# A gated cross-attention block with four expert layers: late stages on 14 tiles of 128 tokens, and a new order for routing and weight pieces

## The chip, the cores and the metric

The kernel runs on one NeuronCore of a Trainium2 chip. Its time is the device time in microseconds (us), the median of several executions. A NeuronCore has five engines that run side by side: TensorE (PE, with its weight loads as PEld), VectorE (DVE), ScalarE (ACT), GpSimd (POOL) and SyncE (SP), which here only issues transfers. Semaphores order them.

## The reference, cut to what matters

```python
# x: 32 x 56 tokens of 128 features; ctx: 32 x 1500 x 128
x = x + tanh(g_xattn) * xattn(layernorm(x), ctx)   # attention, then a feed-forward of 512
x = x + tanh(g_ffn) * moe(layernorm(x))            # four expert layers
# one expert layer: 4 experts, 128 -> 512 -> 128, 2 of 4 chosen per token
logits = x @ rw + rb; probs = softmax(logits); vals, idx = top_k(probs, 2)
xhat = (x - mean) * rsqrt(var + eps); xe = xhat * g + b       # g, b per expert
y = gelu(xe @ w1 + b1) @ w2 + b2                              # every expert, every token
x = sum_e comb_e * (x + y_e)                                  # comb: normalised vals
```

All four experts are computed for every token, so the matrix work doesn't depend on the routing.

## The kernel before, in words

There are B = 32 batches of 56 queries, TOK = 1792 tokens in all. They lie as 16 tiles (TILES) of TP = 112 tokens, two batches each. Four tiles are one of four chunks (CHUNKS) of CW = 448 tokens; in the late stages a chunk is called a group.

- **Attention.** `sequence(b, par)` on each engine does one batch: TensorE key and value projections, maxima, scores and weighted sums; VectorE `maximum` (L950) over pairs of banks and then `shift` (L957, L959); ScalarE exponentials and copies; GpSimd the split of the context `t` into two 16-bit parts (`t_high`, `t_low`) and copies. SP loads `t` two batches ahead (`load_t`). GpSimd adds a bias row to the residual in `residual_bias` (L460), for chunks 0 and 1 in batches 0 and 1, for 2 and 3 in the last two.
- **After the batches** VectorE runs `output_bias` for the four layers: three instructions each (L1085 to L1087) that split the second bias of the experts into 16-bit parts. Then follows the feed-forward in f32 (`dense_rows`, `dense_out`, `dense_tokens`), chunk by chunk, with third and outer norm.
- **Expert layers.** For layer l, group g and expert e, a unit is `hidden` (four banks of 448 columns, three 16-bit matmuls each: 12), ScalarE's `gelu` and 16-bit copy (L848, L843), VectorE's low part (L1189), and `output`: for each tile one matmul with the bias row and 12 with `h` as weights (112 columns) and 128 columns of w2 streaming, then `accumulate` on VectorE (L1209). TensorE does `hidden` of a unit, then `output` of the one before.
- **Routing.** While group g is worked on, the next layer's routing of group g - 1 is prepared: VectorE `e_statistics`, GpSimd `normalise_e` (L536 to L554, which writes `z_grp`), TensorE `transposes_e` (L1646) at e == 3, ScalarE and VectorE `split_xt`, TensorE `logits`, VectorE `compare_experts` and `rank_experts`, GpSimd `gaps`, ScalarE `gate`, GpSimd `weigh_experts`. GpSimd copies the group with L623 and raises `y_saved`; the last accumulation of the following group waits for that.
- **Weight pieces.** GpSimd also splits the next layer's weights in eight pieces (`split_piece`, L476 to L478), four of w1 and four of w2, placed by the tuple `cuts`: pieces cuts[0] to cuts[1] before `weigh_experts`, those up to cuts[2] behind it. In layer 0 each engine has a list of its own for what happens at which group and expert; in the others the pattern repeats.

The order on each engine is the order in which the code is written; nothing else schedules. All matmuls outside the transposes go through the helper at L1291, so a row with that line is told apart by its tiles and shapes: an output matmul reads `128*112 128x128 f16`, a hidden one `128*128 128x448 f16`.

## Time and profile before

| | |
|---|---|
| median of 3 executions | 886.83 us (886.21 to 890.31) |
| the profiled execution | 889.77 us, span of its instructions 888.0 us |
| TensorE busy | 850.6 us, 96% |
| VectorE, ScalarE, GpSimd busy | 649.7, 590.2, 582.2 us |
| mean granted clock of TensorE | 0.989 of full speed |

The span goes from the first to the last instruction. Busy time is the union of an engine's instructions; matmuls overlap, so a busy TensorE need not be at its peak. Attention takes the first 480 us or so, the feed-forward lasts until 517 us, and the four expert layers fill the rest.

### The profile page before, as it was taken

To read this page: it belongs to the slowest core of one execution; us is meant where nothing else is said; L and a number is where in the kernel's file an instruction comes from. 1 tells how busy PE (TensorE), PEld (TensorE's weight loads), DVE (VectorE), ACT (ScalarE), POOL (GpSimd) and SP (SyncE) were. 2 spreads that over 40 slices of the span, in tenths; PEclk is the share of its full clock that TensorE was granted. 3 is DMA by queue.
4 is the path that set the end of the run, shared out by engine and by line. 5 is a ranking of instruction groups with operands and counts; after the bars stand their busy time and mean duration, and the time that the engine had idled before them with its cause. 6 is when DMAs were issued, how large, how long until landed. Compare 5 with 4: busy or idle time off the path is not lost.

```text
span 888.0 us, 36779 instructions
## 1 busy us (share of the span) xinstructions
PE 850.6 (96%) x16188; PEld 629.5 (71%) x16188; DVE 649.7 (73%) x1383; ACT 590.2 (66%) x984; POOL 582.2 (66%) x878
## 2 busy tenths in 40 slices
PE   4899999999999999999998998999999999999997
PEld 3567767677776777677776455877787878788876
DVE  6556666676675766666667687798898988897775
ACT  3555665667655676666665686767677767777775
POOL 7647756757557566575679377789987878786100
PEclk9899999999999999999999998999999999999999
DMA  8111122121221211212101100001101010000000
GB/s 303 35 38 49 62 73 68 42 73 39 73 73 38 73 52 59 73 44 68 38 4 56 42 2 1 1 3 49 49 2 49 7 44 2 1 1 1 13 11 22
DMA packets 10359, 38.44 MB, mean 43 GB/s; under 512 B 1112, under 2 KB 4824, under 8 KB 9184
## 3 DMA queue, kind: packets, MB, share of 16 engines
q1 hardware_dynamic: 9776, 35.39, 11.8%
q8 instruction: 122, 2.00, 0.9%
q10 hardware_dynamic: 432, 0.81, 0.3%
q14 instruction: 29, 0.24, 0.1%
HBM read 35.28 MB, written 0.92 MB: 41 GB/s over the span
## 4 chain that ended last, share of the span: by engine, by line
PE 74%; DVE 12%; POOL 8%; ACT 2%; issue 2%; DMA 1%; POOLq 0%; DVEq 0%; ACTq 0%
PE psum L1291 62%; PE psum L1398 7%; DVE part_max L950 4%; PE psum L1375 3%; DVE q_region L1189 2%; POOL z_grp L554 2%; POOL q_region L478 1%; POOL w_raw L477 1%; POOL e_scale L547 1%; DVE neg L957 1%; DVE y_tm L1209 1%; DMA x_tm<-in_x 1%; DVE neg_max L955 1%; ACT q_region L848 1%; DVE stats L911 1%
## 5 line engine op out<-in xcount | busy, mean ns | idle before, releaser
L950 DVE TENSOR_REDUCE part_max<-psum 112x2 f32<-112x1000 f32 x192 | 230.4, 1200 | 132.2 <-PE psum L1291 132.2
L1189 DVE TENSOR_TENSOR q_region<-q_region 128x448 f16<-128x448 f32 x256 | 173.0, 712 | 40.6 <-ACT q_region L843 39.2
L848 ACT ACTIVATE q_region<-psum,b_fold 128x448 f32<-128x448 f32 x256 | 157.0, 639 | 62.9 <-PE psum L1291 58.5
L422 POOL TENSOR_TENSOR q_region<-q_region,ones 128x500 f16<-128x500 f32 x96 | 97.8, 1019 | 145.8 <-ACT q_region L661 145.8
L728 ACT ACTIVATE q_region<-psum 125x1792 f32<-125x1792 f32 x96 | 159.6, 1663 | 47.9 <-PE psum L1291 47.9
L1291 PE MATMUL psum<-q_region 128*112 128x128 f16 (+2 forms) x1920 | 168.3, 246 | 0.0
L1291 PEld LDWEIGHTS psum<-q_region 128*112 128x112 f16 (+1 forms) x1920 | 128.3, 124 | 31.5 <-POOL q_region L478 0.8
L843 ACT CAST q_region<-q_region 128x448 f16<-128x448 f32 x256 | 139.3, 575 | 0.0
L1291 PEld LDWEIGHTS psum<-q,q_region 32*125 32x125 f32 x3072 | 106.0, 185 | 0.2
L1291 PE MATMUL psum<-q,q_region 32*125 32x112 f32 x3072 | 105.3, 269 | 0.0
L1398 PE MATMUL psum<-q_region 125*32 125x56 f32 x6144 | 102.8, 215 | 1.3 <-issue 1.3
L1398 PEld LDWEIGHTS psum<-q_region 125*32 125x32 f32 x6144 | 83.6, 110 | 26.5 <-issue 23.5
L661 ACT ACTIVATE q_region<-psum 128x500 f32<-128x500 f32 x96 | 56.6, 589 | 65.6 <-PE psum L1291 65.6
L416 POOL TENSOR_TENSOR t_lo<-t,t_hi 128x1500 f16<-128x1500 f32 x32 | 97.2, 3038 | 2.6
L1291 PE MATMUL psum<-w_hi,q_region 128*112 128x128 f16 x1024 | 96.6, 219 | 0.0
L667 ACT ACTIVATE q_region<-psum 125x512 f32<-125x512 f32 x96 | 57.1, 595 | 58.2 <-PE psum L1291 58.2
L1291 PEld LDWEIGHTS psum<-w_hi,q_region 128*112 128x112 f16 x1024 | 93.8, 130 | 1.2 <-issue 0.2
L1291 PE MATMUL psum<-w_lo,q_region 128*112 128x128 f16 x512 | 92.5, 219 | 0.0
L1291 PE MATMUL psum<-q_region,q 32*112 32x500 f16 x384 | 77.7, 401 | 3.4 <-DVE part_max L950 2.3
L1291 PE MATMUL psum<-kv_hi,t_hi 128*125 128x128 f16 x384 | 78.5, 236 | 0.0
L1291 PE MATMUL psum<-kv_lo,t_hi 128*125 128x128 f16 x384 | 72.8, 221 | 0.0
L1291 PE MATMUL psum<-kv_hi,t_lo 128*125 128x128 f16 x384 | 72.7, 222 | 0.0
(185 smaller groups left out, 1624.4 us busy)
## 6 DMA issues: line engine op xcount, KB each, us to landing
t<-in_ctx_t SPq DMA_DIRECT2D x32, 750.0 KB, 4.4
w_raw<-in_w SPq DMA_DIRECT2D x8, 1024.0 KB, 5.6
x_tm<-in_x SPq DMA_DIRECT2D x4, 224.0 KB, 6.6
out<-x_tm SPq DMA_DIRECT2D x4, 224.0 KB, 2.5
squares_s<-in_squares ACTq DMA_DIRECT2D x1, 576.0 KB, 4.9
dense_s<-in_dense SPq DMA_DIRECT2D x1, 512.0 KB, 10.9
rows_s<-in_rows ACTq DMA_DIRECT2D x1, 201.0 KB, 7.5
b_raw<-in_b SPq DMA_DIRECT2D x8, 2.0 KB
```

The source lines that it names most:

```text
L416: T(t_lo[par][:, :], t32[par][:, :], t_hi[par][:, :], sub).then_inc(t_split, 1)
L422: T(k16[par][:, keys], k32[par][:, keys], ones32[:, 0:1].to_broadcast([P, KW]), mul).then_inc(k16_done, 1)
L661: nc.scalar.activation(k32[par][:, r * KW:(r + 1) * KW], bank[K_BANKS[r]][:, 0:KW], ACT.Copy, scale=1.0 / WS).then_inc(k_done, 1)
L667: nc.scalar.activation(v_own[par][0:KP, GT * g:GT * (g + 1), :, 0:HD], bank[V_BANKS[g]][0:KP, :].rearrange("p (t h w) -> p t h w", t=GT, h ...
L728: nc.scalar.activation(probs[ring][0:KP, :, :], psum[0:KP, 0:STRIPS, 0:QW], ACT.Exp).then_inc(prob_done, 1)
L843: nc.scalar.copy(h_hi[par][:, q, :], h32[par][:, q, :]).then_inc(hhi_done, 1)
L848: nc.scalar.activation(h32[par][:, q, :], bank[q][:, 0:CW], ACT.Gelu, scale=1.0 / WS, bias=b1_fold[l % 2][:, k:k + 1]).then_inc(gelu_done, 1)
L950: V.tensor_reduce(out=part_max[0:PAIR, st:st + 2, r], in_=psum[0:PAIR, 5:7, 0:KW], axis=AX.X, op=ALU.max).then_inc(max_read, 1)
L1189: V.tensor_tensor(h_lo[par][:, q, :], h32[par][:, q, :], h_hi[par][:, q, :], sub).then_inc(hlo_done, 1)
L1291: return nc.tensor.matmul(dst, lhs, rhs, start=start, stop=stop)
L1375: nc.tensor.matmul(bank[st][0:KP, 0:QW].rearrange("p (t n) -> p t n", t=GT), scale_h[rows, 0:KP], shift16[par][rows, None, :].to_broadcast ...
L1398: last = nc.tensor.matmul(bank[4][st * SR:(st + 1) * SR, half * NQ:(half + 1) * NQ], v_own[par][0:KP, t, 2 * st + half, :], probs[ring][0: ...
```

## The change

The feed-forward and expert stages no longer use the tiles of 112 tokens. They see the same 1792 tokens as 14 tiles of 128, in four groups of NT = 4, 3, 3 and 4 tiles, so 512, 384, 384 and 512 tokens. The hidden stage streams as many columns as the group has tokens; the output stage has weights of 128 columns and runs once per tile. The layout in SBUF moves with it. As the residual is held by rows, x is loaded a second time in tiles of 128, behind the fourth input norm in SP's order, and `residual_bias` waits for it, now in batches 4 and 5 in place of 0 and 1.

In layer 0 the routing of the groups is moved: transposes of groups 2 and 3 and of the first routing of layer 1 come one unit later or more on all engines, and GpSimd does two pieces of the next layer's weights among the first routings. `cuts` changes: in later layers groups 0 to 3 get 3, 1, 1 and 3 pieces in place of 2 each. The fold of b1 (`fold_b1_rows`, `fold_b1_columns`) moves by an expert, its columns to bank 7, and its wait to the next group. `output_bias` of layer l is done behind batch 3 + l. In the feed-forward `dense_rows(2, 3)` comes before `asked_features` and `dense_out(2)` before the rows of the last group. The `Fori` loops of the expert groups are written out.

```diff
...
 CHUNKS = TOK // CW
 CT = CW // TP
+NT = (4, 3, 3, 4)
+T0 = (0, 4, 7, 10, 14)
+GW = max(NT) * P
...
+        def late_tiles(c):
+
+            return slice(T0[c], T0[c + 1])
+
+        def late_cols(c):
+
+            return slice(T0[c] * P, T0[c + 1] * P)
+
+        def norm_tiles(k, c):
+
+            if k in (LN_THREE, LN_OUTER):
+                return slice(0, P), late_tiles(c), NT[c]
+            return slice(0, TP), slice(CT * c, CT * (c + 1)), CT
+
         def tiles_of(bank_i):
...
+            sp.wait_ge(normed[LN_IN], CHUNKS)
+            sp.dma_start(x_tm[:, 0:T0[-1], :], x.rearrange("(t p) c -> p t c", p=P)).then_inc(x_again, 16)
+
             def load_t(b, par):
...
                 if c == 0:
                     pool.wait_ge(rows_gated, 1)
-                    pool.wait_ge(normed[LN_IN], CHUNKS)
-                T(x_tm[0:TP, chunk(c), :], x_tm[0:TP, chunk(c), :], b3_row[0:TP, None, :].to_broadcast([TP, CT, P]), add).then_inc(x_biased, 1)
+                    pool.wait_ge(x_again, 16)
+                T(x_tm[:, late_tiles(c), :], x_tm[:, late_tiles(c), :], b3_row[:, None, :].to_broadcast([P, NT[c], P]), add).then_inc(x_biased, 1)
 
...
                     query_copy(b + 2, par)
-                    if b < 2:
-                        residual_bias(b)
+                    if 4 <= b < 6:
+                        residual_bias(b - 4)
                 else:
...
@@ -593,9 +611,12 @@
             scale(LN_OUTER, 1)
             scale(LN_THREE, 3)
             gaps(0)
+            split_ready(1)
+            split_piece(1, 0)
             weigh_experts(0, 0)
             first_routing(1)
             scale(LN_OUTER, 2)
+            split_piece(1, 1)
             first_routing(2)
             gaps(1)
...
                 if l == 0 and g == 0:
                     return
                 if l == 0:
-                    cuts = (None, (0, 0, 2), (2, 2, 4), (4, 5, 8))[g]
+                    cuts = (None, (2, 3, 3), (3, 4, 5), (5, 7, 8))[g]
                 else:
-                    cuts = 2 * g, 2 * g + 1, 2 * g + 2
-                if r is not None:
+                    cuts = ((0, 1, 3), (3, 4, 4), (4, 5, 5), (5, 6, 8))[g]
+                if l and r is not None:
                     gaps(r[0])
                 if f is not None:
-                    normalise_e(f[0], f[1], lambda i: y_grp[0:TP, i, :])
-
-                    TS(y_tm[0:TP, chunk(f[2]), :], y_grp[0:TP], ones32[0:TP, 0:1], 1.0, mul, mul).then_inc(y_saved, 1)
+                    normalise_e(f[0], f[1], lambda i: y_grp[:, i, :])
+
+                    TS(y_tm[:, late_tiles(f[2]), :], y_grp[:, 0:NT[f[2]]], ones32[:, 0:1], 1.0, mul, mul).then_inc(y_saved, 1)
+                if not l:
+                    gaps(r[0])
                 if l < LAYERS - 1:
-                    if g == (0 if l else 1):
+                    if l and g == 0:
                         split_ready(l + 1)
                     pieces(l, cuts[0], cuts[1])
                 if r is not None:
...
                 if more:
                     shift(b + 1, 1 - par)
+                if 3 <= b < 3 + LAYERS:
+                    output_bias(b - 3)
 
             def output_bias(l):
...
                     if c == 0:
                         pe.wait_ge(w_loaded, 16)
-                    pe.wait_ge(x2_tr_evac, c + 1)
+                    pe.wait_ge(x2_tr_evac, (2, 2, 3, 4)[c])
                 if k == 4:
...
             dense_rows(2, 1)
             dense_tokens(1)
             dense_rows(2, 2)
+            dense_rows(2, 3)
             asked_features(CHUNKS - 1, LAST_BANK)
-            dense_rows(2, 3)
-            dense_rows(3, 0)
-            dense_rows(3, 1)
             dense_out(2)
-            dense_rows(3, 2)
-            dense_rows(3, 3)
+            for q in range(FT):
+                dense_rows(3, q)
             dense_tokens(2)
             dense_out(3)
...
                 pe.wait_ge(hlo_done, u * FT + FT)
                 if not (is_int(u) and u < 2):
                     pe.wait_ge(acc_done, u - 1)
-                for i in range(CT):
-                    dst, toks = bank[4 + par][0:TP, i * P:(i + 1) * P], slice(i * TP, (i + 1) * TP)
-                    mm(dst, ones_h[:, :], b2_parts[l][:, e * P:(e + 1) * P], True, False)
+                for i in range(NT[g]):
+                    dst, toks = bank[4 + par][:, i * P:(i + 1) * P], slice(i * P, (i + 1) * P)
+                    mm(dst, ones_w[:, :], b2_parts[l][:, e * P:(e + 1) * P], True, False)
                     for q in range(FT):
...
                     hidden(l, g, e)
                     third, fourth = l == 0 and is_int(g, 2), l == 0 and is_int(g, 3)
-                    if second and e == 2:
+                    if second and e == 3:
                         logits(2, 0, 2)
-                    if third and e == 1:
+                    if third and e == 2:
                         logits(CHUNKS - 1, 0, CHUNKS - 1)
-                        transposes_e(CHUNKS, 0)
-                    if third and e == 3:
-                        logits(*p)
-                    if is_int(g, 0) and l < LAYERS - 1 and e == 3:
+                    if fourth and e == 1:
+                        logits(CHUNKS, 1, 0)
+                    if (start and e == 3) or (0 < l < LAYERS - 1 and g == 1 and e == 2):
 
                         pe.wait_ge(b1_done, l + 2)
                     if start and e == 3:
@@ -1756,25 +1782,32 @@
                         output(l - 1 if is_int(g, 0) else l, CHUNKS - 1 if is_int(g, 0) else g - 1, EXPERTS - 1)
                     if start and e == 2:
                         transposes_e(1, 1)
-                    if second and e == 0:
+                    if second and e == 1:
                         transposes_e(2, 2)
-                    if second and e == 2:
+                    if third and e == 0:
                         transposes_e(CHUNKS - 1, CHUNKS - 1)
+                    if third and e == 2:
+                        transposes_e(CHUNKS, 0)
                     if fourth and e == 0:
                         transposes_e(p[0], p[2])
+                    if l and g == 0 and l < LAYERS - 1:
+                        if e == 1:
+                            pe.wait_ge(xtlo_done, p[0] + 1)
+                            fold_b1_rows(l + 1, 6)
+                        if e == 3:
+                            pe.wait_ge(lg_ready, p[0] + 1)
+                            fold_b1_columns(l + 1, 7)
+                    if start and e == 0:
+                        pe.wait_ge(lg_ready, 1)
+                        fold_b1_rows(1, 7)
+                    if start and e == 1:
+                        fold_b1_columns(1, 7)
                     if e == 3 and f is not None and not (l == 0 and g < 3):
                         transposes_e(f[0], f[2])
-                    if is_int(g, 0) and l < LAYERS - 1:
-                        if e == (1 if l else 0):
-                            if l:
-                                pe.wait_ge(xtlo_done, p[0] + 1)
-                            else:
-                                pe.wait_ge(lg_ready, 1)
-                            fold_b1_rows(l + 1, 6 if l else 7)
-                        if e == (2 if l else 1):
-                            fold_b1_columns(l + 1, 6 if l else 7, TP * CT if l else 256)
-
-            expert_groups(pe, group)
+
+            for l in range(LAYERS):
+                for g in range(CHUNKS):
+                    group(l, g)
             output(LAYERS - 1, CHUNKS - 1, EXPERTS - 1)
 
...
```

ScalarE's and VectorE's lists for layer 0 (`split_xt`, `gate`, `compare_experts`, `rank_experts`, `e_statistics`) follow these places, and every tile loop runs over NT tiles and 128 rows.

## Rows read from the trace of the kernel before

**Rows 1.** The page: the span and the engines' busy time.
```profile
span 888.0 us, 36779 instructions
...
PE 850.6 (96%) x16188; PEld 629.5 (71%) x16188; DVE 649.7 (73%) x1383; ACT 590.2 (66%) x984; POOL 582.2 (66%) x878
...
L422 POOL TENSOR_TENSOR q_region<-q_region,ones 128x500 f16<-128x500 f32 x96 | 97.8, 1019 | 145.8 <-ACT q_region L661 145.8
```

**Rows 2.** Windows: length; busy us (instructions) by engine; granted clock; DMA share, GB/s.
```profile
546.00:553.00 7.00, 4.09 (x19) 2.15 (x17) 3.82 (x14) 1.56 (x5) 5.94 (x13) 0.66 0.01 2
...
616.00:705.40 89.40, 88.95 (x1104) 70.41 (x1103) 80.38 (x187) 67.42 (x136) 77.83 (x142) 1.00 0.08 25
705.40:794.70 89.30, 89.12 (x1106) 70.59 (x1105) 78.81 (x187) 67.42 (x136) 71.73 (x133) 1.00 0.04 13
```

**Rows 3.** Timeline of PE, one unit: start, length, instruction, count.
```profile
640.23 2.44 PE L1291 MATMUL psum<-q_region 128*128 128x448 f16 x12
642.50 0.22 PE L1291 MATMUL psum<-b_parts,ones_w 128*112 128x128 f16 x1
...
643.22 0.22 PE L1291 MATMUL psum<-b_parts,ones_w 128*112 128x128 f16 x1
```

**Rows 4.** Timelines of PE and DVE, first expert layer; in brackets idle, releaser.
```profile
516.98 0.54 PE L1291 MATMUL psum<-q_region,w_hi 128*128 128x448 f16 x2
...
534.71 0.60 PE L1646 MATMUL psum<-ident,z_grp 112*128 112x112 f32 x4 [1.52 <-POOL z_grp L554]
...
549.19 1.01 PE L1646 MATMUL psum<-ident,z_grp 112*128 112x112 f32 x4 [2.91 <-POOL z_grp L554]
...
554.48 0.31 PE L1291 MATMUL psum<-b_parts,ones_w 128*112 128x128 f16 x1
...
576.48 1.13 DVE L1209 SCALAR_TENSOR_TENSOR y_grp<-psum,comb_s,y_tm 112x128 f32<-112x128 f32 x4 [1.10 <-POOL y_tm L623]
...
616.08 1.11 PE L1291 MATMUL psum<-q_region 128*128 128x448 f16 x5
```

**Rows 5.** Timeline of DVE: a first maximum, and one output_bias.
```profile
106.40 1.20 DVE L950 TENSOR_REDUCE part_max<-psum 112x2 f32<-112x1000 f32 x1 [1.88 <-PE psum L1291]
...
478.75 0.36 DVE L1085 TENSOR_SCALAR b_raw<-b_raw 128x512 f32<-128x512 f32 x1
...
480.44 0.97 DVE L1087 TENSOR_TENSOR b_parts<-b_raw,b_parts 1x512 f16<-1x512 f32 x1
```

**Rows 6.** Value tiles on PE, and loads by form (busy, mean ns).
```profile
98.98 0.22 PE L1291 MATMUL psum<-kv_hi,t_lo 128*125 128x128 f16 x1
...
99.50 0.22 PE L1291 MATMUL psum<-kv_hi,t_lo 128*125 128x128 f16 x1
...
L1291 PEld LDWEIGHTS psum<-kv_hi,t_lo 128*125 128x125 f16 x384 | 53.1, 138 | 0.0
...
L1291 PEld LDWEIGHTS psum<-q_region 128*128 128x128 f16 x384 | 36.5, 98 | 30.1 <-POOL q_region L478 0.8
```

**Rows 7.** Timelines of POOL and PE in expert layers 0 and 1.
```profile
596.98 0.69 POOL L476 TENSOR_SCALAR q_region<-w_raw,moe_columns_s 128x512 f16<-128x512 f32 x1
...
598.78 1.41 POOL L478 TENSOR_TENSOR q_region<-w_raw,q_region 128x512 f16<-128x512 f32 x1
...
648.68 0.21 POOL L536 TENSOR_TENSOR m_sum<-e_stats_s 112x4 f32<-112x4 f32 x1 [1.08 <-DVE e_stats_s L1113]
...
654.07 3.06 POOL L554 TENSOR_SCALAR z_grp<-y_grp,e_scale,e_shift 112x128 f32<-112x128 f32 x4
...
661.54 0.55 PE L1646 MATMUL psum<-ident,z_grp 112*128 112x112 f32 x4
```

**Rows 8.** Fourth input norm, first use of t for batch 2, t's loads.
```profile
27.28 1.65 ACT L648 ACTIVATE y_tm<-x_tm,ln_shift,ln_scale 112x128 f32<-112x128 f32 x4
...
52.43 0.19 POOL L410 TENSOR_TENSOR t_gate<-ones 128x1 f32<-128x1 f32 x1
...
t<-in_ctx_t SPq DMA_DIRECT2D x32, 750.0 KB, 4.4
```

273 lines of the change are left out of this document (138 added, 135 removed).

## The prediction

> **What bounds the kernel now.** The page and its windows come first [rows 1, 2]. TensorE is busy 96% of the span, and in the two whole expert layers shown it is busy for 88.95 of 89.40 us and 89.12 of 89.30 us, all at the 2.4 GHz level (1.00). VectorE (80.38), ScalarE (67.42) and GpSimd (77.83) have less work in the same 89.4 us, but not much less: GpSimd has 11.6 us to spare in that layer, VectorE 9.0.
>
> The timeline of TensorE then says what its time goes to [rows 3]. The hidden stage of one expert and one group of 448 tokens is 12 matmuls in 642.50 - 640.23 = 2.27 us, 189 ns each. The output stage is, for each tile of 112 tokens, one bias matmul and 12 others in 643.22 - 642.50 = 0.72 us, so 55.5 ns each; over many tiles I read 55.7. This is the issue pace; the 0.22 us of a row is a latency. An output matmul streams 128 columns of the second weight however many tokens its tile holds.
>
> Third, the first expert layer is different: TensorE waits there for others [rows 4]. It runs from 516.98 to 616.08, 99.1 us against 89.4 for the next. The reader should see the idle times in brackets, 1.52 and 2.91 us, both until GpSimd's z_grp. From the second of them on, one transposition and one hidden stage last from 549.19 to 554.48, 5.29 us, where about 0.4 + 2.27 = 2.7 is usual: the window 546 to 553 has a granted clock of 0.66 [rows 2], a part of it at 1.2 GHz. That costs 2.6 us. These three and some smaller waits are about 9 of the 9.7 us between the layers.
>
> Last, the attention batches. Their path passes through VectorE's maxima; what matters here is that VectorE idles 1.88 us between the cast of the shift and the first maximum of the next batch [rows 5].
>
> **The change part by part.**
>
> *Output matmuls.* Before: 16 tiles x 13 x 4 experts x 4 layers = 3328. After: 14 x 13 x 16 = 2912. 416 fewer at 55.7 ns are -23.2 us, 5.8 per layer, if the pace stays. The hidden stage has the same 1792 tokens: 12 matmuls of 512 and of 384 columns cost on average what 12 of 448 do: 0.
>
> *The pace with 128 columns of weights.* The trace has no full load in front of a 128-column matmul. Below: 55.7 stays, as 53.3 ns is what 128 columns take at 2.4 GHz. Above: value tiles, whose loads have 125 columns, go at (99.50 - 98.98) / 9 = 57.8 ns [rows 6], 2.1 more than with 112; carried on, I estimate 59 at 128, +3.3 x 2912 = +9.6 us. But 16-bit loads of a full 128 columns last 98 ns, those of 125 columns 138 [rows 6]: the full load is the shorter one. I take 55.7.
>
> The Trainium skill (TensorE: Matmul & The Clock Gate, "LDWEIGHTS (loading the stationary operand)") says that a load's time grows with its columns, columns / 1.2 ns. If that set the pace, 14 loads of 107 ns would equal 16 of 93, and the sum would lose its -23.2. The pace of 55.7, far under 93, speaks against it. The same page ("Weight-path perf modes") says that loads of exactly 128 columns in a type other than FP32 are read faster; the trace agrees with its 98 ns.
>
> *Logits and transposes.* 192 logit matmuls become 168. They are no slower than the 55.7 of the others: -1.3, and with the shorter full loads perhaps more. The transposes move the same tokens: 0. I take -2 (0 to -4).
>
> *ScalarE, VectorE.* A three-tile unit (one expert, 384 tokens) needs of TensorE 12 x 162 ns (189 x 384/448) + 39 x 55.7 = 4.12 us. ScalarE's 67.42 us over 16 units are 4.2 each at 448 tokens and, by columns, 3.6 at 384. VectorE loses eight accumulated tiles of 1.13 / 4 = 0.28 [rows 4] and keeps about 78 us. The new layer is 89.4 - 5.8 - 0.5 = 83.1. Both stay hidden: 0. Without that cover the excess of either would be paid in full.
>
> *GpSimd in layers 1 and 2.* 77.83 us per layer lose two of 16 tiles of z_grp (3.06 / 4 each [rows 7]): 76.3 of 83.1. The deadline is the transposition at e == 3. In the group from 640.23 the normalising starts at 648.68 and ends at 657.13, 4.4 us before 661.54 [rows 7]. In a three-tile group I get +16.2 for the result and +17.7 for the deadline: 1.5 us of slack. The new cuts give such a group one weight piece and a four-tile group three; a piece is 3.2 us (596.98 to 600.19 [rows 7]), which just fits. I take +1 over both layers (0 to +4).
>
> *Layer 0.* I walked the new order with these durations. Piece 0 now stands ahead of the second routing, 3.2 us in 1.6 of idle time, and one tile less is normalised (-0.8): z_grp comes 0.8 later, TensorE 0.9 later too (a hidden stage of 512 is 2.59 us), so the wait of 1.52 stays. The transposition of group 2 is asked for one unit later: 2.91 and the slow clock behind it go. Late next is ScalarE, which stands at the gate and the outer norm of group 3 behind the same GpSimd (2 to 3 us), and then VectorE, whose last accumulation of group 1 waits for the copy after the normalising: at 576.48 before [rows 4], and at 576 in my walk, since that normalising can only start when its own output is there. From there the shorter units win, and layer 1 starts at 609.7 instead of 616.1: 6.4, what the matmuls above already hold. Extra: 0. Bounds: -9 if every wait goes, +5.8 if GpSimd's chain keeps layer 0 as long as it is.
>
> *Bias rows.* output_bias ran after the last batch and now follows the cast of batches 3 to 6. One took 478.75 to 481.41, 2.7 us, beside a busy GpSimd [rows 5]; the idle time there is 1.88, and TensorE takes up the next maxima when VectorE's first is done. So 0 to 1.2 per batch: +2.4 (0 to +4.8). At its old place VectorE is not on the path: 0.
>
> *x again.* The reload of 896 KB waits on SP for the fourth input norm, which ends at 28.9 [rows 8]; behind it in SP's order is the load of t for batch 2, wanted at 52.43 [rows 8]. By 4.4 us for 750 KB both have landed at about 40. At 16 us for the reload it still is in time: 0 (to +3 if slower). residual_bias in batches 4 and 5 meets a GpSimd that waits for ScalarE (145.8 us in all at L422 [rows 1]): 0.
>
> *Dense stage, fold of b1.* The same tokens in f32 and the same instructions at other places, two of which were short waits: 0 (-1 to +1).
>
> Sum: -23.2 - 2 + 1 + 2.4 = -21.8. The profiled execution took 889.77 us with a span of 888.0; it becomes 868.0. It was 2.9 above the median of 886.83; the same step from the median gives **865 us**.
>
> **The rivals.**
>
> 1. *Full-width loads slow the pace* to 59 ns: +9.6, 875 us. For it: 57.8 at 125 columns. Against: 98 ns. Chance 0.12. As an outright limit by columns the gain goes: -2 + 1 + 2.4 leave 888 us; the 55.7 is against it. Chance 0.03.
> 2. *GpSimd becomes the bound* of layers 0 to 2: 76.3 us of work and some 7 to 10 of waits between its own steps. Only layer 3, which splits no weights, gains its 5.8: 886.8 - 5.8 - 0.5 + 2.4 = 883 us. For it: it idles only 1.08 us at 648.68. Against: it fitted in 89.4 with pieces evenly cut, and the cuts follow the tiles now. Chance 0.08.
> 3. *Layer 0 loses its waits altogether*: 865 - 9 = 856 us. For it: every transposition is asked for later, two pieces are done early. Against: the wait at 576.48. Chance 0.14.
> 4. *Slower than before*: in three-tile groups the transposes come before z_grp, TensorE waits some 3 us and falls to 1.2 GHz behind, as at 549.19. One such place costs 2.9 + 2.6 = 5.5 us. There are eight three-tile groups; from four on (22 us) the gain is gone, with all eight the time is 865 + 44 = 909 us. For it: a slack of 1.5 us. Against: the wait of 1.52 had no such sequel. Chance 0.04.
>
> **How the numbers follow.** The forecast has the rest, 0.59. Low end: rival 3 and a little more, 855. High end: 865 + 5.8 (layer 0 gains nothing) + 2.4 (bias rows) + 3 (GpSimd) = 876, which also holds rival 1. Outside are rivals 2 and 4 and the limit by columns, 0.15. Faster by over 0.5% (4.4 us, what a measurement of this kernel can tell from none): 0.59 + 0.12 + 0.14 and half of rival 2, which lies at that edge, 0.89; within: the other half and the limit by columns, 0.07; slower: 0.04.
>
> **What would show it.** Right: 2912 output matmuls with thirteen in 0.72 us; layers 1 and 2 in about 83 us with TensorE busy throughout; layer 0 about 93; 16-bit loads of 98 ns in the output stage; 0.6 us more in each of batches 3 to 6. Wrong: a pace of 58 or more; TensorE waiting for z_grp in three-tile groups; a granted clock below 1.00 between 560 and 860; attention longer by more than 5 us.

## The result and the profile after

| | before | after |
|---|---|---|
| median, in one comparison | 888.47 us (886.21 to 890.31, 4 runs) | 864.10 us (861.06 to 865.93, 4 runs) |
| profiled execution | 889.77 us, span 888.0 | 864.9 us, span 863.1 |
| ratio | | 0.9734, 95% interval 0.9710 to 0.9758 |

The forecast was 865 us with a range of 855 to 876. The total came out, in part by luck: where the time went shows that terms behind it were off in both directions and cancelled. The median of before is high in this comparison: 9 to 17 executions in each of the later ones gave 886.7 to 887.4 us.

The page of the changed kernel, beside [rows 1]: the span, the busy times, the weight loads of 128 columns, and the reload of x.

```profile
span 863.1 us, 35657 instructions
...
PE 819.4 (95%) x15738; PEld 598.6 (69%) x15738; DVE 630.4 (73%) x1335; ACT 588.9 (68%) x980; POOL 569.7 (66%) x870
...
L1317 PEld LDWEIGHTS psum<-q_region 128*128 128x128 f16 x1728 | 115.2, 98 | 32.3 <-issue 0.8
...
x_tm<-in_x SPq DMA_DIRECT2D x1, 896.0 KB, 5.2
```

The 1728 weight loads of this form take 98 ns on average; before, only 384 had it [rows 6]. TensorE has 450 matmuls fewer: 416 of the output stage, 24 logits and 10 transposes.

Here are windows of the changed kernel, one for each expert layer (columns as in [rows 2]). The fifth is a stretch of layer 0 that matters below.

```profile
516.18:612.35 96.17, 84.09 (x962) 62.74 (x959) 76.68 (x219) 72.57 (x152) 74.00 (x166) 0.95 0.04 13
612.35:694.69 82.34, 81.74 (x995) 62.97 (x993) 75.30 (x177) 67.56 (x136) 71.74 (x137) 1.00 0.08 27
694.69:776.25 81.56, 81.56 (x994) 63.03 (x992) 74.06 (x177) 67.46 (x136) 69.41 (x131) 1.00 0.05 15
776.25:863.10 86.85, 81.18 (x999) 63.28 (x996) 65.94 (x162) 66.32 (x133) 22.50 (x49) 0.99 0.04 12
572.00:586.00 14.00, 7.22 (x65) 6.18 (x64) 9.23 (x21) 4.21 (x11) 11.87 (x31) 0.63 0.00 0
```

The reader is to subtract. Layer by layer, from the first hidden matmul of one to that of the next: before 99.1 (516.98 to 616.08 [rows 4]), 89.7, 89.4 and 92.9 to the end (the layers start at 705.73 and 795.10); after 96.2, 82.3, 81.6, 86.9. That makes -2.9, -7.3, -7.8 and -6.0: 24.1 of the 24.9 us of the span. The other 0.8 lie ahead of 516. The start, up to the first cast of the shift, is 2.2 us shorter. The batches, from the first to the last of these casts, are 1.5 longer. The feed-forward, from the last cast to the first expert matmul, is the same (43.9 us in both).

Next comes a part of one unit of layer 1 on TensorE, beside [rows 3], then the logits of a four-tile group:

```profile
640.38 0.22 PE L1317 MATMUL psum<-b_parts,ones_w 128*128 128x128 f16 x1
640.44 0.83 PE L1317 MATMUL psum<-q_region 128*128 128x128 f16 x12
641.11 0.22 PE L1317 MATMUL psum<-b_parts,ones_w 128*128 128x128 f16 x1
...
648.69 0.17 PE L1317 MATMUL psum<-rw_hi,q_region 128*128 128x4 f16 x1
...
648.97 0.16 PE L1317 MATMUL psum<-rw_hi,q_region 128*128 128x4 f16 x1
```

A tile of thirteen matmuls takes 641.11 - 640.38 = 0.73 us with 128 columns of weights, as it took 0.72 with 112. The twelve logits start within 0.28 us, 25 ns apart. The same stage of the kernel before, which was not shown:

```profile
629.80 0.17 PE L1291 MATMUL psum<-rw_hi,q_region 128*112 128x4 f16 x1
...
630.34 0.19 PE L1291 MATMUL psum<-rw_hi,q_region 128*112 128x4 f16 x1
```

There the twelve start within 0.54 us, 49 ns apart. That a logit would need only half the time was nowhere in the forecast.

Now layer 0, where the forecast was wrong: layer 1 was to start at 609.7, and it starts at 612.35. These are timelines of GpSimd, VectorE and TensorE in the changed kernel:

```profile
565.76 0.44 POOL L553 TENSOR_TENSOR m_sum<-e_stats_s 128x4 f32<-128x4 f32 x1 [6.29 <-DVE e_stats_s L1141]
...
572.69 0.69 POOL L644 TENSOR_SCALAR y_tm<-y_grp,ones 128x512 f32<-128x512 f32 x1
...
574.57 0.69 POOL L492 TENSOR_SCALAR q_region<-w_raw,moe_columns_s 128x512 f16<-128x512 f32 x1
...
576.69 1.33 POOL L494 TENSOR_TENSOR q_region<-w_raw,q_region 128x512 f16<-128x512 f32 x1
...
565.60 1.95 DVE L1220 TENSOR_TENSOR q_region<-q_region 128x384 f16<-128x384 f32 x4
573.48 0.87 DVE L1236 SCALAR_TENSOR_TENSOR y_grp<-psum,comb_s,y_tm 128x128 f32<-128x128 f32 x3 [5.93 <-POOL y_tm L644]
...
574.98 3.46 DVE L1220 TENSOR_TENSOR q_region<-q_region 128x384 f16<-128x384 f32 x4
578.36 0.68 DVE L1146 TENSOR_TENSOR q_region<-psum,q_region 128x512 f16<-128x512 f32 x1
...
579.10 0.19 PE L1317 MATMUL psum<-rw_hi,q_region 128*128 128x4 f16 x1 [6.78 <-DVE q_region L1146]
...
579.44 0.27 PE L1317 MATMUL psum<-b_parts,ones_w 128*128 128x128 f16 x1
...
583.55 0.85 PE L1675 MATMUL psum<-ident,z_grp 128*128 128x128 f32 x3
```

Read it backwards. TensorE idles 6.78 us for the logits of group 3, whose low part VectorE writes at 578.36. VectorE came late because its last accumulation of group 1 waited 5.93 us for GpSimd's copy. GpSimd made the copy late because it had stood idle for 6.29 us until the statistics of group 0, which the change moved from the third to the fourth expert of group 1.

Another part of this wait has a second cause. Ahead of the low part for the logits VectorE computes the four low parts of the unit (L1220). They took 3.46 us at 574.98, where four as large took 1.95 at 565.60. GpSimd split a weight piece beside them, from 574.57 to 578.02. By these rows about 1.5 of the 6.78 us belong to that piece, which the new `cuts` put there.

Behind the wait the output stage of 39 matmuls runs from 579.44 to 583.44, 4.00 us from its first start to its last, where the same stage takes 2.12 elsewhere: the granted clock of 0.63 in the window from 572 to 586 is a part of it at 1.2 GHz. So of the waits of 1.52 and 2.91 us [rows 4], the first stayed (1.66 us at 534.29) and the second went, with its slow clock. A longer one, with a slow clock of its own, came 30 us later.

### The profile page after: what moved, and what is told of

Read it like the earlier page. It is cut to its first block, busy times and chain, and to the rows that moved or that the text cites. A ratio compares the mean times of both kernels' runs of the same rounds, so it can differ in the third digit from the quotient of the medians.

```text
span 863.1 us, 35657 instructions
## 1 busy us (share of the span) xinstructions
PE 819.4 (95%) x15738; PEld 598.6 (69%) x15738; DVE 630.4 (73%) x1335; ACT 588.9 (68%) x980; POOL 569.7 (66%) x870
## 4 chain that ended last, share of the span: by engine, by line
PE 75%; DVE 15%; POOL 4%; ACT 3%; issue 2%; DMA 1%; DVEq 0%; POOLq 0%; ACTq 0%
PE psum L1317 63%; PE psum L1424 7%; DVE part_max L978 5%; PE psum L1401 3%; DVE q_region L1220 2%; ACT q_region L872 1%; ACT q_region L867 1%; POOL z_grp L571 1%; DVE neg L985 1%; DVE stats L939 1%; DMA x_tm<-in_x 1%; DVE neg_max L983 1%; PE psum L1675 1%; DVE b_parts L1116 1%; PE psum L1332 0%
## 5 line engine op out<-in xcount | busy, mean ns | idle before, releaser
L438 POOL TENSOR_TENSOR q_region<-q_region,ones 128x500 f16<-128x500 f32 x96 | 100.1, 1043 | 144.3 <-ACT q_region L685 144.3
L1220 DVE TENSOR_TENSOR q_region<-q_region 128x512 f16<-128x512 f32 (+1 forms) x256 | 167.8, 695 | 33.7 <-ACT q_region L867 32.5
L872 ACT ACTIVATE q_region<-psum,b_fold 128x512 f32<-128x512 f32 (+1 forms) x256 | 157.4, 641 | 45.5 <-PE psum L1317 41.3
L1317 PE MATMUL psum<-q_region 128*128 128x128 f16 (+2 forms) x1728 | 156.4, 249 | 0.0
L867 ACT CAST q_region<-q_region 128x512 f16<-128x512 f32 (+1 forms) x256 | 138.9, 573 | 0.0
L1317 PEld LDWEIGHTS psum<-q_region 128*128 128x128 f16 x1728 | 115.2, 98 | 32.3 <-issue 0.8
L1317 PE MATMUL psum<-w_hi,q_region 128*128 128x128 f16 x896 | 86.7, 222 | 0.0
L1317 PE MATMUL psum<-w_lo,q_region 128*128 128x128 f16 x448 | 82.4, 222 | 0.0
L1317 PEld LDWEIGHTS psum<-w_hi,q_region 128*128 128x128 f16 x896 | 74.7, 99 | 1.7
```

The lines of the kernel that those rows point to most:

```text
L438: T(k16[par][:, keys], k32[par][:, keys], ones32[:, 0:1].to_broadcast([P, KW]), mul).then_inc(k16_done, 1)
L867: nc.scalar.copy(h_hi[par][:, q, 0:n], h32[par][:, q, 0:n]).then_inc(hhi_done, 1)
L872: nc.scalar.activation(h32[par][:, q, 0:n], bank[q][:, 0:n], ACT.Gelu, scale=1.0 / WS, bias=b1_fold[l % 2][:, k:k + 1]).then_inc(gelu_done, 1)
L1220: V.tensor_tensor(h_lo[par][:, q, 0:n], h32[par][:, q, 0:n], h_hi[par][:, q, 0:n], sub).then_inc(hlo_done, 1)
L1317: return nc.tensor.matmul(dst, lhs, rhs, start=start, stop=stop)
```

## The experiments

All times of whole kernels below are medians; ratios are to the kernel before in the same comparison. The lengths of layers, batches and waits come from the one profiled execution of each run.

### Bias rows behind the last batch, after the gather

```diff
-                if 3 <= b < 3 + LAYERS:
-                    output_bias(b - 3)
...
             gather_sums(B - 1)
             invert_sums(B - 1)
+            for l in range(LAYERS):
+                output_bias(l)
```

> The changed kernel with one edit undone: the four output_bias calls stand after the last attention batch again. In the changed kernel's trace the cast of the shift comes every 13.82 us in batches 3 to 6 and every 13.37 us in the others, so the four batches hold 4 x 0.45 = 1.8 us more. Theory (the bias rows stand on the attention path): all batches 13.37 us, 1.8 us less in all, 862.3 us against 864.1. Rival (VectorE's work before the feed-forward stage was on the path too): at the tail they cost 4 x 2.7 us beside other work, and part of it comes back: the feed-forward stage starts later by more than the batches won, and the time is the same or up to 2 us longer.

869.39 us, ratio 0.9799 (0.9773 to 0.9825): 5.3 us slower than the changed kernel, on the rival's side and further than the rival's 2 us. The batches won 1.6 us, and from the last cast to the first expert matmul it took 50.5 us instead of 43.9. Here are VectorE's timeline and a row of TensorE's:

```profile
490.84 0.68 DVE L1115 TENSOR_TENSOR b_parts<-b_raw,b_parts 1x512 f16<-1x512 f32 x1
491.55 0.75 DVE L1064 SCALAR_TENSOR_TENSOR f_t<-psum,columns_s,f_t 128x512 f32<-128x512 f32 x1
...
492.36 0.66 PE L1587 MATMUL psum<-ident,f_t 128*128 128x128 f32 x4 [3.04 <-DVE f_t L1064]
```

The second row is the first residual of the feed-forward, the head of that stage, and it stands right behind the last bias row. TensorE waits 3.04 us for it. A part of the 6.6 us is clock: from the last cast to the first expert matmul the granted clock is 0.90, against 0.96 in the changed kernel. This was not the old place, though: before the change the bias rows stood ahead of the last gather of the sums.

### Bias rows at their old place

```diff
+            for l in range(LAYERS):
+                output_bias(l)
             gather_sums(B - 1)
             invert_sums(B - 1)
```

> The changed kernel with the bias rows exactly where they stood before the change: after the last attention batch, ahead of the last gather of the sums (the run that had them behind that gather put them ahead of the first residual of the dense stage and lost 6.6 us there while the batches won 1.8). Theory (at the old place they delay the last gather: in the kernel before it came at 489.88, in the changed kernel at 485.67; but GpSimd's division of the last batch follows and other work is late too): the batches win 1.8 us and the time from the last cast to the feed-forward stage grows by 1 to 4 us, so the total is 0 to 2 us longer than 864.1. Rival (the forecast: at the old place they cost nothing): 1.8 us shorter, 862.3. Rival (they are on the path in full): 5 us longer, 869.

863.85 us, ratio 0.9730 (0.9702 to 0.9758); the changed kernel has 0.9734. The medians can't tell them apart. In the profile the batches take 422.90 us from the first to the last cast instead of 424.52 (-1.6), as in every run with the rows out of the batches. The feed-forward takes 44.2 us instead of 43.9, but this difference is not resolved: with the rows at the old place it is 44.2, 43.7 and 45.0 in the three runs that have it so (the other two are the last two runs below), and with the rows in the batches it is 43.3 to 43.9 in eight runs and 46.3 in one. So the rows cost 1.6 us or a little more in the batches, as I forecast, and 0 to some 1.5 us at the old place. Behind the last gather they cost 6.6.

### Statistics of group 0 early

```diff
-                    if second and e == 3:
+                    if second and e == 2:
                         e_statistics(f[0], lambda i: y_grp[:, i, :])
```

> The changed kernel with one line moved: VectorE takes the routing statistics of group 0 for layer 1 behind the third expert of group 1 (e == 2, where it stood before the change) and not behind the fourth. In the changed kernel's trace GpSimd idles 6.29 us until these statistics come at 565.76; its normalising and its copy of y_grp follow until 573.4, VectorE's last accumulation of group 1 waits 5.93 us for that copy, ScalarE 3.67 us for the gate, and TensorE idles 7.1 us from 571.99 to 579.10 and then runs at 1.2 GHz until about 585. Theory (the late statistics are the head of this chain): GpSimd starts about 5 us earlier, but its z_grp still waits for the transposition of group 3 (end 565.96), so the copy lands at about 569.5: 3.9 us earlier. TensorE's wait shrinks from 7.1 to about 3 us, and some of the 2 to 3 us of slow clock goes: 858 us (856 to 860.5). Rival (TensorE's order: logits of group 3 stand ahead of an output stage): wait and slow clock stay as they are, 864. Rival (work only shifts: ScalarE or GpSimd is the bound of layer 0): the start of layer 1 stays at 612 within 1 us, 863 to 864.

861.06 us, ratio 0.9699 (0.9673 to 0.9726). Windows of layer 0, and TensorE's logits of group 3:

```profile
517.97:608.58 90.61, 82.68 (x962) 61.62 (x959) 76.45 (x219) 72.49 (x152) 74.51 (x166) 0.98 0.04 14
```
```profile
576.74 0.19 PE L1317 MATMUL psum<-rw_hi,q_region 128*128 128x4 f16 x1 [2.62 <-DVE q_region L1146]
```

The wait fell from 6.78 to 2.62 us and layer 0 from 96.2 to 90.6 us. So one line takes 5.6 us off layer 0, and the mechanism of the theory stands. Its range for the total, 856 to 860.5 us, was missed by half a microsecond: the median fell by 3.0 us only. In the profiled execution the span fell by 3.8 us, as a start 1.4 us longer and batches 0.4 us longer took back the rest.

### The copy ahead of the normalising

```diff
-                    normalise_e(f[0], f[1], lambda i: y_grp[:, i, :])
-
-                    TS(y_tm[:, late_tiles(f[2]), :], y_grp[:, 0:NT[f[2]]], ones32[:, 0:1], 1.0, mul, mul).then_inc(y_saved, 1)
+                    if not l:
+                        pool.wait_ge(e_stats, f[0] + 1)
+                        TS(y_tm[:, late_tiles(f[2]), :], y_grp[:, 0:NT[f[2]]], ones32[:, 0:1], 1.0, mul, mul).then_inc(y_saved, 1)
+                        pool.wait_ge(y_saved, CHUNKS * (l if g else l - 1) + f[2] + 2)
+                        normalise_e(f[0], f[1], lambda i: y_tm[:, T0[f[2]] + i, :])
+                    else:
...
```

> The changed kernel with GpSimd's copy of y_grp to y_tm ahead of the normalising in layer 0, which then reads y_tm; the statistics stay late. This takes the normalising out of VectorE's way alone: y_saved comes at about 566.5 instead of 573.4. ScalarE's gate of group 2 stays behind the normalising (574.6). Theory (VectorE's wait for the copy holds TensorE): the logits of group 3 go at about 572.5 instead of 579.1, then TensorE waits 1 to 3 us for ScalarE behind the gate: 859 us (857 to 861). Rival (the gate of group 2 holds it as much as the copy does): wait moves to the hidden stage behind and keeps its length, 863 to 864.

861.77 us, ratio 0.9712 (0.9685 to 0.9739). This lies between theory and rival: TensorE waits 4.42 us instead of 6.78, and layer 0 takes 92.5, 3.6 less. (The feed-forward of this profiled execution took 46.3 us, 2.4 more than in the changed kernel with the same code, at a granted clock of 0.89 instead of 0.96. Compare the layer and not the span.) VectorE shows why:

```profile
575.69 0.68 DVE L1146 BATCH_NORM_STATS2 e_stats_s<-y_grp 128x6 f32<-128x128 f32 x3 [4.81 <-POOL z_grp L571]
```

The wait for the copy is gone, and the very next instruction waits for the same GpSimd: new statistics may not overwrite the old ones until the normalising has read them. I had not listed that.

### Both, and both with the next statistics later

The second of the two also moves the statistics of group 1 for layer 1 behind `split_xt(3)`:

```diff
-                        elif not second:
+                        elif not second and not third:
                             e_statistics(f[0], lambda i: y_grp[:, i, :])
...
+                    if third and e == 1:
+                        e_statistics(f[0], lambda i: y_grp[:, i, :])
```

> Both edits of the last two runs together: group 0's statistics early, and GpSimd's copy of y_grp ahead of the normalising in layer 0. With the early statistics alone TensorE still waits 2.95 us for the logits of group 3, behind the copy that waits for z_grp; with the copy alone VectorE's wait only moved on to the next statistics, which wait for the end of the normalising (575.69). Theory (the two waits are in one chain through e_normed): VectorE's last accumulation of group 1 no longer waits, but the statistics behind it wait for z_grp until about 570.5, and TensorE waits 1 to 2 us instead of 2.95: layer 0 in 89 to 90 us against 90.6, 859.5 us. Rival: the time is that of the early statistics alone, 861.

> The same two edits, and VectorE takes the next statistics (of group 1 for layer 1) one unit later, behind the split of group 3's features, so that nothing between it and the logits of group 3 waits for GpSimd. Theory: no wait of TensorE over 0.5 us after 560; layer 0 in about 88 us, 90.6 less 2.95 and the rest of the slow clock: 858 us. Rival (ScalarE's gate of group 2, which waits for GpSimd, or GpSimd's own 43 us of work in 54 is the next bound): TensorE waits 1 to 3 us at the hidden stage behind or at the next transposes, 860 to 861.

Both edits: 855.43 us, ratio 0.9646 (0.9623 to 0.9670), better than theory and rival. With the statistics later: 856.81, 0.9660 (0.9633 to 0.9688), no different. The windows of layer 0 and of the place of the old wait, and TensorE there, with both edits:

```profile
516.20:602.57 86.37, 81.27 (x961) 60.15 (x958) 74.22 (x218) 72.54 (x152) 74.33 (x166) 1.00 0.04 14
571.00:583.00 12.00, 11.48 (x134) 8.37 (x133) 9.02 (x27) 9.77 (x22) 10.60 (x26) 1.00 0.02 5
```
```profile
571.97 0.33 PE L1322 MATMUL psum<-q_region,w_lo 128*128 128x384 f16 x1
572.24 0.18 PE L1322 MATMUL psum<-rw_hi,q_region 128*128 128x4 f16 x1
```

The logits follow the hidden stage without a wait, the granted clock is 1.00, and layer 0 has shrunk by 9.8 us against the changed kernel. The two edits alone took off 5.6 and 3.6 us, so they nearly add. With both, VectorE's low parts are also done ahead of GpSimd's weight piece and take 1.95 us instead of 3.46. Of the two, the place of the statistics is what the change had moved; the copy stood behind the normalising before the change too, so its 3.6 us are a new gain. The prediction's bound for a layer 0 without any wait, 9 us under its own 92.7, is 83.7 us and was not reached.

### The output stage with as many matmuls as before

```diff
-                for i in range(NT[g]):
+                for i in (*range(NT[g]), *range(NT[g] - 3)):
```

in `output`: the first tile of a four-tile group is computed twice, which makes 16 tiles again.

> The changed kernel with the first tile of each four-tile group's output stage computed twice into the same place: again 16 tiles of 13 matmuls per expert and layer, 416 matmuls more, all with 128 columns of weights, and everything else (elementwise widths, groups, logits) as after the change. The output is the same. Theory (the gain is the number of matmuls at the issue pace): 416 x 55.7 ns = 23.2 us more, 887.3 us; layers 1 and 2 at 5.8 us more each, 88.1. Rival (a part of the gain came from fewer and larger elementwise operations or from logits): layers 1 and 2 still take 5.8 more, but the total is clearly under 888 because layer 0 hides some of it in its waits: 883 to 886.

883.06 us, ratio 0.9949 (0.9930 to 0.9968), 19 us more than the changed kernel and at the rival's lower end. These are the windows of layer 0 and layer 2:

```profile
516.96:613.68 96.72, 87.61 (x1052) 67.31 (x1049) 77.65 (x220) 72.51 (x152) 75.48 (x168) 0.96 0.04 13
701.06:788.44 87.38, 87.38 (x1098) 68.87 (x1096) 75.54 (x177) 67.42 (x136) 68.97 (x131) 1.00 0.04 14
```

Layer 2 takes 87.38 instead of 81.56: +5.82 for 104 matmuls, 56.0 ns each, about the price of the forecast. Layer 0 takes 96.72 instead of 96.17: +0.55 for as many. So in layer 0 of the changed kernel TensorE can do these 5.8 us of work for 0.55, because the chain through GpSimd sets its length. By the same reading, taking such work away there wins as little; that half was not tried alone.

### 112 columns of weights

```diff
-                        mm(dst, h_hi[par][:, q, toks], w2_hi[s][:, w], False, False)
+                        mm(dst[0:W], h_hi[par][:, q, toks], w2_hi[s][:, w], False, False)
...
-                    mm(dst, hi, rw_lo[:, cols], False, False)
+                    mm(dst[0:W], hi[:, 0:W], rw_lo[:, cols], False, False)
```

with W = 112, for the twelve matmuls of a tile and the last two of its three logits. The kernel leaves out 16 of the 128 tokens of each tile in these products.

> The changed kernel with 112 instead of 128 columns of weights in the output stage (12 of 13 matmuls) and in two of the three logit matmuls of a tile; the number of matmuls is the same. It leaves out 16 of the 128 tokens of every tile in these products. Theory (the output matmul goes at the pace of its 128 streamed columns, whatever the load): output stage stays at 55.6 to 55.7 ns, 0 from it. The logits, which stream 4 columns, go at 49 ns in the kernel before (112 columns) and at 25 ns in the changed one: 112 x 24 ns = 2.7 us more if it is the width. 866.8 us. Rival (the load bounds both): with 112 columns the output stage is slower or faster by over 1 ns a matmul, 2.7 us or more beside the logits. Rival (the logits' pace has another cause than the width): logits stay at 25 ns, 864.

867.00 us, ratio 0.9782 (0.9751 to 0.9814). The theory had 866.8, but a difference of 2.9 us between medians of four is near what such medians scatter by; in the profiled executions layers 1 to 3 together are 1.6 us longer (layer 3, which has no logits, by 0.4) and layer 0 is 0.4 shorter. TensorE's timeline decides it:

```profile
639.93 0.22 PE L1318 MATMUL psum<-b_parts,ones_w 128*128 128x128 f16 x1
639.98 0.83 PE L1318 MATMUL psum<-q_region 128*112 128x128 f16 x12
640.65 0.22 PE L1318 MATMUL psum<-b_parts,ones_w 128*128 128x128 f16 x1
...
648.62 0.17 PE L1318 MATMUL psum<-rw_hi,q_region 128*128 128x4 f16 x1
...
649.09 0.19 PE L1318 MATMUL psum<-rw_hi,q_region 128*112 128x4 f16 x1
```

The output tile keeps its 0.72 us: for these matmuls of 128 columns a load of 112 columns and one of 128 give the same pace. The twelve logits now need 0.47 us instead of 0.28: with one load in three full, (25 + 2 x 49) / 3 = 41 ns forecast, 43 measured. So the width of the load is what halved the logits.

### Weight pieces cut as before

```diff
-                    cuts = (None, (2, 3, 3), (3, 4, 5), (5, 7, 8))[g]
+                    cuts = (None, (0, 0, 2), (2, 2, 4), (4, 5, 8))[g]
...
-                    cuts = ((0, 1, 3), (3, 4, 4), (4, 5, 5), (5, 6, 8))[g]
+                    cuts = 2 * g, 2 * g + 1, 2 * g + 2
```

and no pieces among the first routings.

> The changed kernel with GpSimd's weight pieces cut as before the change: two pieces in every group of layers 1 and 2, none in the first routing, and 2, 2 and 4 in groups 1 to 3 of layer 0. Theory (the forecast's slack of 1.5 us in a three-tile group is real, and a second piece of 3.2 us there does not fit): TensorE waits for z_grp at the transposes of the three-tile groups of layers 1 and 2, about 1.7 us each, four or five times, some with the slow clock behind: layers 1 and 2 in 84 to 88 us instead of 82.3 and 81.6. In layer 0 the wait of 1.66 us at the second transposes goes (piece 0 is no longer ahead of it), but group 3 has four pieces and layer 1's first weights come late: 0 to 3 us. Total 868 to 874. Rival (GpSimd has room in every group): layers 1 and 2 as they are, total 862 to 865.

860.66 us, ratio 0.9692 (0.9667 to 0.9716): 3.4 us faster than the changed kernel, where I expected slower. The rival had room in every group and 862 to 865. Here are layers 0, 1 and 2 (layer 0 runs from 515.85 to 607.11, the same 91.26 us):

```profile
516.03:607.29 91.26, 82.57 (x956) 61.53 (x955) 74.83 (x217) 72.27 (x151) 69.82 (x160) 0.98 0.04 13
607.11:690.51 83.40, 82.05 (x995) 62.99 (x993) 76.88 (x179) 67.28 (x137) 77.37 (x145) 1.00 0.08 27
690.51:773.25 82.74, 81.87 (x995) 62.90 (x993) 74.84 (x178) 67.41 (x136) 68.80 (x131) 1.00 0.05 15
```

The result has both signs in it. The new cuts gain 1.1 and 1.2 us in layers 1 and 2, less than the 1.7 us at each three-tile group that I had reckoned: in this run GpSimd's z_grp there ends at 666.7 and TensorE's transposes start at 667.9, so even two pieces fit, and TensorE never waits for z_grp in these layers. In layer 0 the new cuts cost 4.9 us. The run undoes them all at once, so this sum is not split by a run, but two parts of it can be read. Without the two pieces among the first routings the second transposes come without a wait, here in the first row:

```profile
532.12 0.50 PE L1672 MATMUL psum<-ident,z_grp 128*128 128x128 f32 x3
...
575.47 0.18 PE L1314 MATMUL psum<-rw_hi,q_region 128*128 128x4 f16 x1 [5.20 <-DVE q_region L1143]
```

From the start of the layer this is 1.8 us earlier than in the changed kernel. And the long wait is 1.6 us shorter, though VectorE waits as long for the copy (5.90 us against 5.93): no weight piece stands beside its four low parts, and they take 1.97 us instead of 3.46.

### Pieces later on top of the two edits, with the bias rows back, and one piece moved on

```diff
-            split_ready(1)
-            split_piece(1, 0)
...
-            split_piece(1, 1)
+            split_ready(1)
+            split_piece(1, 0)
             first_routing(2)
...
             first_routing(3)
+            split_piece(1, 1)
```

> The version with early statistics and the copy ahead of the normalising, and GpSimd's first two weight pieces of layer 1 one routing later each: piece 0 where piece 1 stood, piece 1 behind the fourth routing. In the version without this TensorE waits 1.66 us at the second transposes (GpSimd's z_grp of group 1, after piece 0 of 3.8 us), ScalarE 2.73 us for the gate of group 1 and 1.37 for an outer norm. Theory (piece 0 stands in that chain): the wait of 1.66 goes, and the two 0.9 us waits before the output stage at 548 and the hidden stage at 551 shrink: layer 0 in 83 to 85 us instead of 86.4, 853 us. Rival (VectorE's statistics, which come at 523.5, hold the routing anyway, or the later pieces run into the normalising of group 4): the same 86 us, 855.5.

> The same, and the bias rows where they stood before the change. Their own run gave batches 1.6 us shorter and a dense stage 0.3 us longer, which the medians (863.85 against 864.1) did not resolve. Theory: 1.3 us less than the version without, 851.7. Rival (with other waits gone the dense stage pays for them): the same or 1 us more.

Pieces later: 854.71 us, ratio 0.9630 (0.9603 to 0.9657); layer 0 takes 86.25 us against 86.37, on the rival's side. With the bias rows back: 854.50, 0.9629 (0.9610 to 0.9648), the rival again and not the 851.7 of the theory; the batches take 422.93 us and the feed-forward 43.7. Here are GpSimd and TensorE in the first of the two:

```profile
560.15 1.34 POOL L494 TENSOR_TENSOR q_region<-w_raw,q_region 128x512 f16<-128x512 f32 x1
561.47 1.38 POOL L644 TENSOR_SCALAR y_tm<-y_grp,ones 128x512 f32<-128x512 f32 x1
...
573.04 0.18 PE L1322 MATMUL psum<-rw_hi,q_region 128*128 128x4 f16 x1 [0.86 <-DVE q_region L1151]
```

The second transposes have no wait any more, and layer 0 is no shorter. Piece 1 ended at 561.5, just ahead of the copy, and I took it that the 1.7 us won were paid back behind it. So it was moved once more, into group 1:

```diff
-            split_piece(1, 1)
...
-                    cuts = (None, (2, 3, 3), (3, 4, 5), (5, 7, 8))[g]
+                    cuts = (None, (1, 2, 3), (3, 4, 5), (5, 7, 8))[g]
```

> The last version with GpSimd's second piece of layer 1 moved once more, from behind the fourth routing into group 1, so that group 1 has one piece ahead of the weights of its experts and one behind. In the version before it the wait of 1.66 us at the second transposes was gone, but piece 1 at 558.71 to 561.49 stood ahead of the copy of y_grp, VectorE came 0.8 us later, and TensorE waited before the output stage at 563.3 and 1.2 us for the logits of group 3; layer 0 took 86.3 us as before. Theory (that gain was given back to piece 1): layer 0 in 84 to 85 us and 852.5 to 853 us in all. Rival (the piece behind the weights delays the next copy and z_grp, due at about 585): a wait of 1 to 2 us at the transposes of the next group, 854.5.

855.51 us, ratio 0.9638 (0.9611 to 0.9665), layer 0 in 86.8: no gain, 1 us over the rival's 854.5, and the wait is at an output stage and not at the next transposes. GpSimd, VectorE and TensorE there:

```profile
574.11 1.33 POOL L494 TENSOR_TENSOR q_region<-w_raw,q_region 128x512 f16<-128x512 f32 x1
575.42 1.27 POOL L643 TENSOR_SCALAR y_tm<-y_grp,ones 128x384 f32<-128x384 f32 x1
...
572.79 0.87 DVE L1240 SCALAR_TENSOR_TENSOR y_tm<-psum,comb_s,y_tm 128x128 f32<-128x128 f32 x3 [2.70 <-POOL comb_s L597]
573.69 3.41 DVE L1224 TENSOR_TENSOR q_region<-q_region 128x384 f16<-128x384 f32 x4
...
577.15 0.23 PE L1321 MATMUL psum<-b_parts,ones_w 128*128 128x128 f16 x1 [1.96 <-DVE q_region L1224]
```

The copy of group 1 starts late, behind that piece, but nothing waits for it here. TensorE waits for VectorE's low parts. These start behind an accumulation that waited 2.70 us for `comb_s`, and they take 3.41 us beside GpSimd's piece and copy. In the run before VectorE also waited 2.70 us for `comb_s`, but its low parts then took 1.97 us, and TensorE waited 0.52. So the low parts account for the longer wait.

Five versions with both edits lie between 854.5 and 856.8 us, and no comparison separates them; layer 0 is 86.3 to 87.1 us in all. Their medians are 7 to 10 us under that of the changed kernel, and they beat the kernel before by 3.4 to 3.7%.

## Why the prediction was right, and which of its steps were not

1. **Output matmuls, -23.2.** The price was right (56.0 ns each in the run with two tiles more), the place was not: the repeated tiles cost 5.8 us each in layers 2 and 3 and 5.0 in layer 1, but only 0.55 in layer 0. That is 17 us by layers and 19 by medians. So of the -23.2, some 4 to 6 us were not to be had in this order.
2. **The pace with 128 columns.** This was right, 0.73 us a tile. The estimate of 59 from the value tiles, rival 1, falls; 112 and 128 columns give the same. I put 0.12 on it for a trend that the 98 ns already spoke against.
3. **Logits, -2 (0 to -4).** This was too small, and the true size lies outside its bounds. Four logit stages a layer took 4 x 0.59 = 2.4 us of TensorE's time and now take 2 x 0.30 + 2 x 0.22 = 1.0: -1.3 a layer, -5.3 in all, of which layers 1 and 2 show 1.3 each. "No slower than the 55.7 of the others" took the output pace for matmuls that stream 4 columns. The trace before already had them 49 ns apart, and the loads behind them at 98 ns for the full form.
4. **Layer 0, "extra 0".** This is the step that failed. The walk gave layer 1 a start at 609.7, 6.4 us gained; it was 612.35, and 2.9 gained. VectorE's wait at 576 was in the walk, and it came (573.5). What I left out is what stands behind it: `split_xt(3)` on VectorE, and on TensorE the logits of group 3 ahead of an output stage that could have run. A late VectorE became 6.78 us of an idle TensorE, and 1.9 us of slow clock in the stage after it. I priced the wait where it stood and not what was queued behind. The walk also had each duration as it stood in the trace before; the 3.46 us of the low parts beside a weight piece, 1.5 more than without one, were not in it. Layer 0 came out 3.5 us over its forecast of 92.7, inside the upper bound of +5.8.
5. **GpSimd in layers 1 and 2, +1.** Nothing was lost there: GpSimd has 71.74 us of work in the 82.34 of layer 1, not 76.3, TensorE never waits for z_grp, and the granted clock is 1.00. The slack of 1.5 us was too pessimistic, as the old cuts show. With the logits this makes 82.3 and 81.6 us where I had 83.1. Rival 2 (GpSimd as the bound) and rival 4 (slower, from four such places) did not come. The upper end of rival 4, 909 us, counted eight three-tile groups, but layer 3 prepares no routing: six are left, 33 us and 898. The mechanism of rival 4, a wait of TensorE and 1.2 GHz behind it, did come in one place, in layer 0 and by another path.
6. **Bias rows, +2.4.** Four batches are 0.44 us longer each, +1.8. These are the casts ahead of the first and of the second bias rows in the changed kernel:

```profile
101.71 0.28 DVE L987 CAST shift<-psum 128x112 f16<-128x112 f32 x1 [0.34 <-PE psum L1317]
...
115.53 0.28 DVE L987 CAST shift<-psum 128x112 f16<-128x112 f32 x1 [0.34 <-PE psum L1317]
```

   They are 13.82 us apart, where most other batches have 13.37. The rows take 2.4 us here, from 101.90 to 104.30, and VectorE had 1.88 us of idle time at that place [rows 5]: what is on the path is about what does not fit into it. The size was fair. "At its old place VectorE is not on the path" was not contradicted, but 0 to some 1.5 us are left open, and it holds only for the place ahead of the last gather.
7. **x again, 0.** This was right as far as the profile shows: the load was issued at 29.6 and took 5.2 us for the 896 KB, and the three batches from the second cast on keep their 13.4 us.
8. **Feed-forward, 0.** This was right as a sum, 43.9 us in both.
9. **The start.** 2.2 us of the 24.9 are probably not of the change. The clock of TensorE between 30 and 46 us was granted 0.79 in the profiled execution of before and 1.00 in that of after. In the profiled executions of all fourteen kernels it was 0.79, 0.89 or 1.00. With 0.79 the first cast of the shift came at 48.2 to 50.2, with 1.00 at 45.9 to 48.2. The changed kernel and the experiments have the same code up to there, and their first casts still lie 4.3 us apart. I estimate that medians of 4 to 10 runs carry this as an uncertainty of about 1 to 2 us.

The sum by parts is: layer 0 -2.9 (forecast -6.4), layers 1 to 3 -21.2 (forecast 3 x -5.8 - 1.5 + 1, about -18), attention +1.5 (forecast +2.4), the start -2.2. So the 3.5 us by which layer 0 was forecast too well were made up by the 3.3 us by which the layers behind it were forecast too cautiously; that these two cancel is luck. The total of -24.9 of the spans against -21.8 is then mostly the start.

Rival 3, layer 0 without its waits, was priced at 856 and given 0.14. The change did not do that. The two edits to layer 0 reached the number, 855.4, but not by the rival's sum: their layer 0 takes 86.4 us and not 83.7.

## What to carry to other kernels

When a wait moves, walk on from it: what is queued behind the waiting instruction on its own engine, and which engine asks for that next. Here a copy on GpSimd held VectorE, the operation after it was one that TensorE needed, and TensorE's order put it ahead of work that was ready. Before counting saved instructions as saved time, ask for each stage whether TensorE sets its length: the same 104 matmuls were worth 5.8 us in layer 2 and 0.55 in layer 0. Read small effects from the length of the stage and not from the total: apart, the two edits took 5.6 and 3.6 us off layer 0 and together 9.8, which nearly add, while the medians fell by 3.0, 2.3 and 8.7 us. And when a wait moves, see what then runs side by side: the same four instructions of VectorE took 1.95 us alone and 3.4 us beside a weight piece of GpSimd.

## What the runs showed of the hardware that I had not expected

- Matmuls that stream 4 columns are started 25 ns apart when their 16-bit weights have all 128 columns, and 49 ns apart with 112. Matmuls that stream 128 columns are started 55.7 to 56 ns apart with either.
- One idle time of 6.78 us in TensorE was followed by a stage of 39 matmuls in 4.00 us that takes 2.12 at full clock. After 2.62 us of idle time the same stage took 3.42 us, a part of it slow. The idle times of 1.96, 1.66 and 0.9 us had no such sequel.
- VectorE's four low parts of 384 columns (two inputs in SBUF) took 1.95 to 1.98 us in most places, but 3.46, 3.45, 3.41 and 3.28 us where GpSimd was splitting a weight piece at the same time (574.98 in the changed kernel, 572.64 with the statistics early, 573.69 in the last run, 576.23 with the old cuts). No run was made to separate this; the old cuts, which take the piece away from that place, brought the 3.46 us back to 1.97.
- Between 30 and 46 us the granted clock differed between kernels with the same code up to there (0.79 to 1.00), and the first cast came at 45.9 to 50.2 us. The clock is only a part of that: with 1.00 alone it came at 45.9 to 48.2.
